# Reordering the first forty microseconds of a conditional convolution and FFN kernel

### What does this kernel compute?

```python
# cond branch: 128 batches, K=8 expert kernels, x is (128, 32, 512)
h = gelu(gelu(cond @ W0 + b0) @ W1 + b1)
att = softmax(h @ W2 + b2)                       # (128, 8)
agg_w = einsum('bk,koi->boi', att, weight)       # a 32x32 matrix for each batch
agg_b = att @ bias_k
y = einsum('boi,bih->boh', agg_w, x) + agg_b[:, :, None]
# FFN with low-rank experts
result = y @ W_base.T + b_base
ax, probs = y @ A_w.T, softmax(y @ router_w.T)   # rank 16, 8 experts
mixed = einsum('bsr,erq,bse->bsq', ax, cores, probs)
return x + result + 2.0 * (mixed @ B_w.T)
```

### What was edited?

On SyncE's queue the first two blocks of W_base are issued third and fourth; W1 and the low-rank and router rows (`ar_sb`) go to ScalarE's queue, W2 and b2 to GpSimd's. On TensorE the filler transposes are replaced by four small matmuls at the start, the low-rank rows are transposed before h1, W block 0 between h1 and h2, block 1 after h2. ScalarE makes the high part of block 0, and its early load of the exponential's table (by `exp_one`) is gone: the table is loaded ahead of the first real exponential, behind the high part of tile 0. The bias b2 is added by VectorE. W blocks 2 and 3 are transposed around the first product. On GpSimd the bias rows and the bias table `sbias` are put ahead of `low_x(5)`; on VectorE `low_u(3, 0)` is put ahead of two small low parts.

```diff
-WARM = {"start": 8, "condT": 2, "h1": 3, "h2": 1}
+WARM = 4
...
             sp.dma_start(cond_sb[:], cond).then_inc(ld_cond, 16)
             sp.dma_start(W0_sb[:], W0).then_inc(ld_w0, 16)
-            sp.dma_start(W1_sb[:], W1).then_inc(ld_w1, 16)
-            sp.dma_start(ar_sb[0:R, :], A_w).then_inc(ld_ar, 16)
-            sp.dma_start(ar_sb[R:SM, :], router_w).then_inc(ld_ar, 16)
             load_wb(0)
...
             pool.wait_ge(al_ok, 2)
-            low_x(5)
-            pool.wait_ge(xT_lp_ok, 3)
             bias_rows_of(0)
...
             pool.wait_ge(sbias_p_ok, 1)
+            low_x(5)
+            pool.wait_ge(xT_lp_ok, 3)
             for p in range(2, PAIRS):
...
             def keep_busy(n):
                 for _ in range(n):
-                    pe.transpose(banks[:, U0, 0:P], ident[:], ident[:])
+                    pe.matmul(banks[:, U0, 0:CH], warm[:], warm[:, 0:CH], start=True, stop=True)
...
+            pe.wait_ge(warm_set, 1)
+            keep_busy(WARM)
             pe.wait_ge(ident_ok, 2)
-            keep_busy(WARM["start"])
             pe.wait_ge(ld_cond, 16)
             pe.transpose(pz[:, 0:P], cond_sb[:], ident[:]).then_inc(condT_ps, 1)
...
+            pe.matmul(pz[:, P:2 * P], W0_sb[:], condT[:], start=True, stop=True).then_inc(h1_ps, 1)
+            transposes_w(0)
+            pe.wait_ge(wsum_a_ok, 1)
+            pe.wait_ge(ld_w1, 16)
+            pe.wait_ge(h1_ok, 1)
+            pe.matmul(wsum_bc, wsum_a[:].to_broadcast([SM, P]), ident[0:SM, 0:SM], start=True, stop=True)
+            pe.matmul(pz[:, 0:P], W1_sb[:], h1T[:], start=True, stop=True).then_inc(h2_ps, 1)
+            transposes_w(1)
...
             transposes_x(1)
...
             product(0, 0)
+            transposes_w(2)
...
-            transposes_w(2)
-            product(1, 0, 0, DC // 2)
             transposes_w(3)
-            product(1, 0, DC // 2, DC)
+            product(1, 0)
...
+            high_w(0)
             act.wait_ge(ld_b1, 16)
             act.wait_ge(h2_ps, 1)
             act.activation(h2T[:], pz[:, 0:P], ACT.Gelu, bias=b1_col[:, 0:1]).then_inc(h2_ok, 1)
-            act.activation(exp_one[:], one[:], ACT.Exp)
             high_w(1)
...
+            high_x(0)
             act.wait_ge(cnmax_ok, 1)
...
             routed(0)
+            low_u(3, 0)
             dve.wait_ge(bwT_h_ok, 2)
...
             low(wsum_hl[:, 1, :], wsumT, wsum_hl[:, 0, :]).then_inc(wsum_l_ok, 1)
-            low_u(3, 0)
```

More of the change, by code:

```diff
@@ L71, in adaln_ffn @@
         gelu_one = sb("gelu_one", [P, 1])
-        exp_one = sb("exp_one", [P, 1])
-        ones_row = sb("ones_row", [1, P])
+        warm = sb("warm", [P, P])
         cond_sb = sb("cond_sb", [P, P])
@@ L81, in adaln_ffn @@
         b1_col = sb("b1_col", [P, 1])
-        b2_row = sb("b2_row", [1, KC])
+        b2_bc = sb("b2_bc", [P, KC])
         h1T = sb("h1T", [P, P])
         h2T = sb("h2T", [P, P])
+        clog = sb("clog", [P, KC])
         cnmax = sb("cnmax", [P, 1])
@@ L152, in adaln_ffn @@
         R1, U0 = 4, 5
-        xT_bank = (U0 + 1, 1)
+        xT_bank = (U0 + 1, 3)
         def xT_ps_of(t):
             return banks[:, xT_bank[t]].rearrange("p (c n) -> p c n", c=DC)
-        w_banks = [banks[:, c] for c in range(OB)]
+        w_banks = [banks[:, b] for b in (0, 1, 2, 1)]
         arT = banks[:, R1, 0:DC * SM]
@@ L210, in adaln_ffn @@
         rows_back, tail_rows = sem("rows_back"), sem("tail_rows")
-        one_set, ones_set, zeros_set, w0_h_ok = sem("one_set"), sem("ones_set"), sem("zeros_set"), sem("w0_h_ok")
+        one_set, warm_set, zeros_set = sem("one_set"), sem("warm_set"), sem("zeros_set")
         masks_ok, sel4_ok, sel_ok, kw4_ok = sem("masks_ok"), sem("sel4_ok"), sem("sel_ok"), sem("kw4_ok")
@@ L217, in adaln_ffn @@
         h1_ps, h1_ok, h2_ps, h2_ok = sem("h1_ps"), sem("h1_ok"), sem("h2_ps"), sem("h2_ok")
-        clog_ps, cnmax_ok, cexp_ok = sem("clog_ps"), sem("cnmax_ok"), sem("cexp_ok")
+        clog_ps, clog_ok, cnmax_ok, cexp_ok = sem("clog_ps"), sem("clog_ok"), sem("cnmax_ok"), sem("cexp_ok")
         crinv_ok, att_t_ok, att_s_ok = sem("crinv_ok"), sem("att_t_ok"), sem("att_s_ok")
@@ L223, in adaln_ffn @@
         ablk_ok, ah_ok, al_ok = sem("ablk_ok"), sem("ah_ok"), sem("al_ok")
-        aggb_ps, aggb_hl_ok, aggb_col_ok = sem("aggb_ps"), sem("aggb_hl_ok"), sem("aggb_col_ok")
+        aggb_ps, aggb_row_ps_ok, aggb_hl_ok, aggb_col_ok = (
+            sem("aggb_ps"), sem("aggb_row_ps_ok"), sem("aggb_hl_ok"), sem("aggb_col_ok"))
         arT_ps, arT_h_ok, arT_l_ok = sem("arT_ps"), sem("arT_h_ok"), sem("arT_l_ok")
@@ L379, in _ @@
                                pattern=[[-1, P]], channel_multiplier=1).then_inc(ident_ok, 1)
+            pool.dma_start(W2_sb[:], W2).then_inc(ld_w2, 16)
+            pool.dma_start(b2_bc[:], b2.unsqueeze(0).to_broadcast([P, KC])).then_inc(ld_b2, 16)
             pool.dma_start(kwn[:], weight.rearrange("(c k) o i one -> (k o) c (i one)", c=KCH)).then_inc(ld_kw, 16)
@@ L563, in transposes_x @@
                 pe.wait_ge(ld_x[t], 16)
-                if t == 1:
-                    pe.wait_ge(wT_l_ok, 2)
                 for k in range(DC):
@@ L596, in _ @@
             last.then_inc(arT_ps, 1)
+            pe.wait_ge(ld_w0, 16)
+            pe.wait_ge(condT_ok, 1)
+            pe.matmul(pz[:, P:2 * P], W0_sb[:], condT[:], start=True, stop=True).then_inc(h1_ps, 1)
[6 more added lines that the diff above has]
+            transposes_w(1)
+            pe.wait_ge(ld_w2, 16)
+            pe.wait_ge(h2_ok, 1)
+            pe.matmul(pz[:, P:P + KC], h2T[:], W2_sb[:], start=True, stop=True).then_inc(clog_ps, 1)
             transposes_x(0)
@@ L624, in _ @@
             pe.wait_ge(kbblk_ok, 1)
-            pe.matmul(aggb_col_ps, kbblk[:].rearrange("p s o -> p (s o)"), attm[:], start=True, stop=True)
-            pe.matmul(aggb_row_ps, attm[:], kbblk[:].rearrange("p s o -> p (s o)"),
+            pe.matmul(aggb_col_ps, kbblk[:].rearrange("p s o -> p (s o)"), attm[:],
                       start=True, stop=True).then_inc(aggb_ps, 1)
             product(1, 1)
+            pe.wait_ge(aggb_col_ok, 1)
+            pe.transpose(aggb_row_ps, aggb_col[:], ident[:]).then_inc(aggb_row_ps_ok, 1)
             product(2, 0)
@@ L739, in final_second @@
                                ACT.Copy).then_inc(final_act_ok, 1)
+            act.dma_start(ar_sb[0:R, :], A_w).then_inc(ld_ar, 16)
+            act.dma_start(ar_sb[R:SM, :], router_w).then_inc(ld_ar, 16)
             act.dma_start(b0_col[:], b0.unsqueeze(1)).then_inc(ld_b0, 16)
+            act.dma_start(W1_sb[:], W1).then_inc(ld_w1, 16)
             act.dma_start(b1_col[:], b1.unsqueeze(1)).then_inc(ld_b1, 16)
-            act.dma_start(W2_sb[:], W2).then_inc(ld_w2, 16)
-            act.dma_start(b2_row[:], b2.unsqueeze(0)).then_inc(ld_b2, 16)
             act.wait_ge(one_set, 1)
             act.activation(gelu_one[:], one[:], ACT.Gelu)
+            act.wait_ge(arT_ps, 1)
+            act.activation(WT_h[:, :, 0, OH:OH + SM], arT.rearrange("p (c s) -> p c s", c=DC),
+                           ACT.Copy).then_inc(arT_h_ok, 1)
             act.wait_ge(ld_b0, 16)
@@ L752, in _ @@
             act.activation(h2T[:], pz[:, 0:P], ACT.Gelu, bias=b1_col[:, 0:1]).then_inc(h2_ok, 1)
-            act.activation(exp_one[:], one[:], ACT.Exp)
             high_w(1)
-            act.wait_ge(arT_ps, 1)
-            act.activation(WT_h[:, :, 0, OH:OH + SM], arT.rearrange("p (c s) -> p c s", c=DC),
-                           ACT.Copy).then_inc(arT_h_ok, 1)
+            high_x(0)
             act.wait_ge(cnmax_ok, 1)
[L759 to L763, removed]
+            act.activation(cexp[:], clog[:], ACT.Exp, bias=cnmax[:, 0:1], accum_out=csum[:, 0:1]).then_inc(cexp_ok, 1)
             high_x(1)
-            sum_w(1)
             high_u(0, 0)
+            high_w(2)
             act.wait_ge(attcol_ps_ok, 1)
             act.activation(attcol[:].rearrange("p t k -> p (t k)"), attcol_ps, ACT.Copy).then_inc(attcol_ok, 1)
-            high_w(2)
             high_w(3)
+            sum_w(1)
             high_u(1, 0)
@@ L773, in _ @@
             act.activation(attm[:], attm_ps, ACT.Copy).then_inc(attm_ok, 1)
-            sum_w(2)
             high_x(2)
@@ L777, in _ @@
             high_matrices(0)
-            sum_w(3)
+            sum_w(2)
             high_u(1, 1)
             high_x(3)
+            sum_w(3)
             high_u(2, 0)
@@ L911, in low_w @@
             def low_w(c):
[L912 to L915, removed]
+                dve.wait_ge(wT_h_ok, c + 1)
                 cols = slice(c % 2 * P, (c % 2 + 1) * P)
@@ L922, in sum_w @@
                 dve.tensor_reduce(wsum_col[:, c:c + 1], Wb_sb[:, c, :], AX_X, ALU.add).then_inc(wsum_d_ok, 1)
+            dve.memset(warm[:], 1.0).then_inc(warm_set, 1)
             dve.memset(one[:], 1.0).then_inc(one_set, 1)
-            dve.memset(ones_row[:], 1.0).then_inc(ones_set, 1)
             dve.wait_ge(ident_ok, 2)
@@ L937, in _ @@
```

(16 more changed lines are left out.)

### Where does the old version spend its time?

One profiled execution on the slowest core, in us unless ns is written; L12 is line 12 of the kernel. 1 busy time (PEld: TensorE's weight loads), 2 busy tenths in 40 slices (PEclk: granted clock), 3 DMA queues, 4 the chain that ended last, 5 costly groups with the idle time before them and its releaser, 6 DMA issues.

```text
span 156.9 us, 3627 instructions
## 1 busy us (share of the span) xinstructions
PE 148.3 (95%) x1160; PEld 144.7 (92%) x1160; DVE 132.4 (84%) x274; ACT 77.5 (49%) x236; POOL 117.1 (75%) x162
## 2 busy tenths in 40 slices
PE   6989899995999999999999999999999999998991
PEld 5779799895999999999999999999999999997990
DVE  3584978992999989999998999999999999967781
ACT  3585748634445545463627264545445454634421
POOL 7774596499999999879797978879787878795100
PEclk9999999999999999999999999999999999999999
DMA  4999914199989292929375665648342516030315
GB/s 72 274 275 193 200 23 142 40 309 214 257 272 257 85 281 109 255 101 261 124 231 178 203 198 195 205 168 240 107 165 77 191 65 205 13 131 0 134 45 222
DMA packets 27552, 26.34 MB, mean 168 GB/s; under 512 B 2756, under 2 KB 18884, under 8 KB 27534
## 3 DMA queue, kind: packets, MB, share of 16 engines
q1 hardware_dynamic: 26764, 25.87, 58.2%
q0 software_dynamic: 192, 0.11, 0.4%
q10 hardware_dynamic: 578, 0.14, 0.4%
HBM read 17.67 MB, written 8.39 MB: 166 GB/s over the span
## 4 chain that ended last, share of the span: by engine, by line
PE 82%; DVE 6%; POOL 4%; ACT 2%; issue 2%; DVEq 0%; POOLq 0%; ACTq 0%
PE banks L476 54%; PE banks L487 14%; PE banks L544 4%; PE banks L553 2%; PE pz L525 2%; DVE z L880 2%; DVE WT_l L836 1%; PE pz L533 1%; PE banks L558 1%; DVE u_l L836 1%; PE pz L534 1%; POOL sbias L427 1%; POOL xT_l L331 1%; ACT xT_h L693 1%; ACT u_h L699 1%
## 5 line engine op out<-in xcount | busy, mean ns | idle before, releaser
L476 PE MATMUL banks<-WT_h,xT_h 128*128 128x280 f32 (+1 forms) x256 | 75.1, 293 | 2.4 <-DVE u_l L836 2.0
L476 PE MATMUL banks<-WT_l,xT_h 128*128 128x280 f32 (+1 forms) x256 | 73.2, 286 | 0.0
L476 PE MATMUL banks<-WT_h,xT_l 128*128 128x280 f32 (+1 forms) x256 | 73.1, 285 | 0.0
L476 PEld LDWEIGHTS banks<-WT_h,xT_h 128*128 128x128 f32 x256 | 48.1, 188 | 3.4 <-DVE u_l L836 2.6
L699 ACT ACTIVATE u_h<-banks 128x280 fp32r<-128x280 f32 (+1 forms) x64 | 25.1, 393 | 49.0 <-PE banks L476 48.7
L476 PEld LDWEIGHTS banks<-WT_l,xT_h 128*128 128x128 f32 x256 | 48.2, 188 | 0.0
L476 PEld LDWEIGHTS banks<-WT_h,xT_l 128*128 128x128 f32 x256 | 48.1, 188 | 0.0
L331 POOL TENSOR_TENSOR xT_l<-xT,xT_h 128x512 fp32r<-128x512 f32 x29 | 37.7, 1299 | 4.7 <-ACT xT_h L693 2.6
L836 DVE TENSOR_TENSOR u_l<-banks,u_h 128x280 fp32r<-128x280 f32 (+1 forms) x64 | 27.5, 430 | 9.1 <-ACT u_h L699 8.5
L845 DVE STREAM_TRANSPOSE xT<-x_re 128x512 f32<-128x512 f32 x30 | 33.2, 1106 | 0.3 <-issue 0.3
L880 DVE SCALAR_TENSOR_TENSOR z<-small,rinv,eprob 128x128 f32<-128x128 f32 x32 | 25.5, 835 | 1.6
(11 more groups left out here) (126 smaller groups left out, 200.9 us busy)
## 6 DMA issues: line engine op xcount, KB each, us to landing
x_sb<-in_x_dram SPq DMA_DIRECT2D x32, 256.0 KB, 3.3
out_dram<-out_sb SPq DMA_DIRECT2D x31, 256.0 KB, 2.0
x_re<-in_x_dram SPq DMA_DIRECT2D x60, 128.0 KB, 3.9
Wb_sb<-in_L_ffn_W_base_dram SPq DMA_DIRECT2D x4, 256.0 KB, 4.1
W_sb<-in_L_cond_W_dram SPq DMA_DIRECT2D x2, 64.0 KB, 2.4
out_dram<-out_sb ACTq DMA_DIRECT2D x1, 128.0 KB, 2.2
out_dram<-out_sb SPq DMA_DIRECT2D x1, 128.0 KB, 2.3
cond_sb<-in_cond_dram SPq DMA_DIRECT2D x1, 64.0 KB, 2.3
```

Of the source, the lines that this page charges most:

```text
L476: last = pe.matmul(u_ps_of(t, h), a[:, t % TBUFS, c, :], w[:, c, h, 0:COLS[h]], start=(c == 0 and n == 0), stop=(c == DC - 1 and n == 2))
```

### How fast was the old version?

| | |
|---|---|
| median of 3 runs | 158.63 us (158.35 to 158.68) |
| the profiled execution, its span | 158.68 us, 156.9 us |
| PE busy | 148.3 us (95%) |
| DVE busy | 132.4 us (84%) |
| POOL busy | 117.1 us (75%) |
| ACT busy | 77.5 us (49%) |
| PE in the chain that ended last | 82% of the span |
| granted TensorE clock | full in all of the 40 slices |

### What happened to the run time?

New time over old: 1.0052, so slower.

The changed kernel takes 159.49 us (median of 4, 159.13 to 159.53) against 158.52 us for the kernel before in the same session: a ratio of 1.0052, 95% interval 1.0038 to 1.0066. It is slower by 0.8 us (1.0 us by the medians), where 3.6 us less was forecast.

The account below looks back on a forecast made before the run. TensorE's matmuls were taken to set the pace from about 40 us, so only earlier savings count: 1.9 + 0.4 + 1.3 = 3.6 us, from 158.63 to 155.0 us, with 153.9 to 157.3 eight times in ten.

Parts of the forecast that it names:

- the head's sum: Opening through tile 0's second half: W block 0 issued 1.36 us earlier and shorter waits gain 1.9 us.
- The way named for ending slower: Opening: with far fewer fillers TensorE drops to its lower clock, giving about 160 us; chance of ending slower 0.07.
- The late part: TensorE's two waits for u's low part at 28 and 37 us shrink, by 0.4 and 1.3 us.
- TensorE's wait at 28 us: Short wait for u's low part: goes as low_u(3, 0) no longer follows two small VectorE operations, 0.4 us.
- the one at 37 us: Long 1.6 us wait for u's low part: bias work in GpSimd's idle time removes most, counted 1.3 us.

### Why was the prediction wrong?

**The main cause.** The first part of the kernel, the head, came out 2.7 us later (159.49 us against 156.80 for the kernel before with only the change's two late moves: GpSimd's bias table and one low part of u put earlier), because small loads came late, and TensorE's slow start, told below, held the same step nearly as long. Some 2 us of that hang on one new load: the copy of b2's 32 bytes to 128 partitions, put near the front of GpSimd's queue. With that load alone replaced by one of the same size that reads 128 different rows, the kernel took 157.37 us instead of 159.49. (These 2 us are all that the load brings with it: without it TensorE also came to full pace at 10.26 us instead of about 15, in the executions profiled, and how much goes through that was not separated.) While it stands, from 5.5 to 6.5 us, 17 packets of GpSimd's queue fill 94.7% of the 16 transfer engines' time and all transfers together move 81 GB/s, against 387 in the kernel before; without it the share is 2.4% and the rate 254 GB/s. Behind it the bias column b1, the mixing weights and bias_k come in late (waited for until 9.27, 10.17 and 12.29 us), and GpSimd, which needs the last two before it can issue its other loads and begin mixing, starts its first mixing step at 17.14 us instead of 13.81. The Trainium skill, "DMA: Bandwidth & Descriptors", section "Queues, rings and completion order", says that an engine goes round the queues packet by packet; the traces fit that, as the slow packets of one queue held up the others' (SyncE's, with W in it, got 11.9% of the engines in that microsecond).

**The step that failed** was in the head's sum. W block 0 is issued 1.36 us earlier, and following the waits with the durations of before gave a first product at 9.2 us and 1.9 us gained; the first product came at 12.54 us. W did come earlier (its transposes began at 5.68 us instead of 6.40, though its block took 4.0 us to land instead of 3.3), but the durations of before did not hold for the loads that were moved or now stood behind others: the mixing weights took 7.1 us from issue to landing instead of 3.5, the second bias column 6.6 instead of at most 2.6, bias_k 8.5 instead of 3.2. Only the issue of W was counted and not what the other loads would wait for. With the placing of all early loads undone, the kernel took 158.09 us, 1.4 us less than the changed one. The sum also kept TensorE's matmuls at the pace of before, which is the second delay.

**The second delay, in parallel.** The way named for ending slower, TensorE at its lower level with few fillers, came true as well: in the changed kernel the matmuls of the first product start 0.23 us apart until 15 us instead of 0.13, and its product (0, 0) takes 2.84 us (12.54 to 15.38) instead of 1.65. By itself that is dear: in the old order, with the old loads and the late moves, the change's four small matmuls in place of the 14 filler transposes cost 1.9 us (158.67 against 156.80). In the changed kernel the two delays end almost together: GpSimd gets through its late loads and to its first mixing step at 17.14 us, and the attention weights for that step, which come along TensorE's path, would have held it until about 17.07 us (an estimate from the 0.53 us that pass between their copy and the step in the kernel before). So taking one away leaves the other. With the loads put back and the pace still low the step came at 16.50 us, after 4.82 us of waiting for those weights. With enough fillers the pace was full by 6.9 us, but the step came at 19.02 us behind GpSimd's loads, TensorE waited 3.2 us for GpSimd's late results, and the kernel took 160.17 us. The delays overlap, and their prices do not add; the last run does not price the late loads exactly, as they came later still there (the mixing weights after 9.0 us). The prediction gave the pace too little chance and too high a price (to about 160 us, 5 us above its forecast). That the measured 159.49 us lies near this 160 is luck, for the late loads, which it did not foresee, are in it. Nor was the clock full everywhere before, as it read from that column: the kernel before ran at half pace until about 7.0 us by the distance of its matmuls. The two levels, 1.2 and 2.4 GHz, are those of the Trainium skill, "TensorE: Matmul & The Clock Gate", section "What's actually happening"; 280 columns in 0.233 us (1.2 a nanosecond) agree with the lower, and in 0.13 us (2.2) come near the upper.

**The late part was right.** Counted were 0.4 us of TensorE's wait at 28 us and 1.3 us of the one at 37 us; the two late moves alone took 158.46 us to 156.80, 1.66 us. The split was a little off: the wait at 28 us went (product (4, 0) at 27.62 us instead of 28.19), but a wait of 0.5 us for the low part of `cores` at 29.9 us took it back, so nearly all comes from putting the bias table into GpSimd's idle time. In the changed kernel the same waits are gone, and this gain is what the head's 2.7 us ate up.

**What stays open.** Whether the new order of the lists would bring the 1.9 us with its loads on time and TensorE at full pace: in the three runs meant for it (loads put back with the fillers of before, 157.75 us; with many more fillers, 158.86; with the low-rank rows loaded early and transposed behind W's first block, 158.00) TensorE waited for a load between 4 and 6.3 us and full pace came to stay only at 14.4, 11.2 and 13.1 us. The single runs of these kernels spread over 1.8 to 2.5 us, where the kernel before spreads over 0.7 us at most. Why the engines take about 1 us for each packet of that copy was not tried either; on ScalarE's queue the same copy did them no harm (3.3 us to landing, ScalarE's queue at 3.7% of the engines' time in the 2 us before that).

### What carries over to other kernels?

When loads are moved, price every load that now stands beside or behind another from its issue to its landing, not only the one brought forward; the small ones that start a chain (a bias column, a table that GpSimd needs first) were among what ended last here. Look in the trace for a microsecond in which the transfer engines are full and few bytes move, and at which queue fills them. Before a filler is taken out, check the distance between matmul starts and not only the granted clock, and when two delays overlap, expect that taking one away gives less than its price until the other is gone too.

### What was not expected of the hardware?

- A copy of 32 bytes to 128 partitions on GpSimd's queue (4 KB in all) held the 16 transfer engines for about a microsecond: 17 packets at 0.89 us on average, and the kernel 1.9 to 2.1 us longer.
- Putting the 14 fillers back into the changed kernel did not bring full pace (first product at half pace until 15.6 us), though the kernel before, with the same fillers, had it from about 7.0 us on; from 4.1 to 4.7 us the changed list has the four transposes of 24 rows ahead of h1. Whether they are the reason is not shown.
- At half pace the granted clock read 1.00 in all stretches of the kernels before and after. In the run with the loads put back and many more fillers it read 0.50 from 8 to 11 us, where TensorE fell back after full pace, and 1.00 at half pace ahead of that.
